# Keys and values of an attention layer made a stage earlier, and the attention step written anew

## The edit

Keys and values of all heads and batches are made in the bitnet stage and kept in DRAM (`k_rows`, `v_rows`); attention loads them. In each bitnet tile t of batch b, PE makes the key products of pairs 2t and 2t+1 and the value products of the tile's 128 context rows (two groups of four pairs), each six fp32r matmuls of 512 columns, into one bank for keys and one for values. ACT copies keys out of PSUM, DVE values, SP stores both. The bank of the keys is also that of the turned q; the output has one bank where it had two. ACT and POOL split all weights of keys and values once at the start, and the context once per batch; only the query weights' halves still go through DRAM. DVE's `add_out` moves ahead of the row maximum, ACT's `copy_qT` ahead of gelu. The norm stage is gone: attention normalises the batch ahead within its steps. The query product becomes six fp32r matmuls. Both heads of a pair are taken together: a step has four blocks of two scores, four banks hold scores, and one bank serves the weighing of values and, one half after the other, the product with W0. POOL rounds and splits the loaded keys. W0 is loaded once.

```diff
--- bitnet: SP, DVE
+                def store_kv(b, t):
+                    sp.wait_ge(v_saved, 8 * b + 2 * t + 2)
+                    sp.dma_start(k.v_rows[bass.ds(b, 1), :, :, t, :]..., vs[:, t % 2, :, :]).then_inc(kv_out[t % 2], 16)
+                    sp.wait_ge(k_saved, 8 * b + 2 * t + 2)
+                    sp.dma_start(k.k_rows[bass.ds(b, 1), 2 * t:2 * t + 2, :, :]..., ks[:, t % 2, :, :]).then_inc(kv_out[t % 2], 16)
...
+                def save_v(b, t, g, first):
+                    dve.wait_ge(v_made, 8 * b + 2 * t + g + 1)
+                    if g == 0 and not (first and t < 2):
+                        dve.wait_ge(kv_out[t % 2], 32 * (2 * b + t // 2))
+                    dve.tensor_copy(vs[:, t % 2, g, :], vp[:]).then_inc(v_saved, 1)
--- bitnet: PE
+                def product(bank, lhs, rhs, done):
+                    for n, (x, y) in enumerate(((0, 0), (0, 1), (1, 0))):
+                        for c in range(DC):
+                            last = pe.matmul(bank[:], lhs(x, c), rhs(y, c), start=..., stop=...)
+                    last.then_inc(done, 1)
...
                         if not (first and t < 3):
                             second_product(n - 3, (t - 3) % NT, first)
+                        make_v(b, w, t, 0, first)          # waits v_saved of the one before
+                        if not last and t == 3:
+                            pe.wait_ge(qT_ready, b + 2)
+                        make_k(b, w, t, 0, first)          # waits k_saved of the one before
                         if not (first and t < 2):
                             turn(n - 2, (t - 2) % NT, first and t == 2)
+                        make_v(b, w, t, 1, first)
+                        make_k(b, w, t, 1, first)
--- bitnet: ACT
+                each_batch(act, lambda: (normalize(0), weights_hi(), context_hi(0, 0, True), copy_qT(0, True)), body, after)
--- attention: PE, one step
+                        scores(s, p, 0)
+                        if new: ... project_q(p2, w2)
+                        if old: turn(n - 2, 2)
+                        if older: output((p - 2) % PAIRS, s - 2, 1)
+                        scores(s, p, 1)
+                        if old: turn(n - 1, 3)
+                        scores(s, p, 2)
+                        turn(n, 0)
+                        if old: weigh_v(b1, p1, s - 1)
+                        if p in (5, 6) and not last: ... turn_xn(b + 1, p - 5, jp[:])
+                        scores(s, p, 3)
+                        turn(n + 1, 1)
+                        if old: output(p1, s - 1, 0)
...
+                def weigh_v(b, p, s):
+                    pe.wait_ge(a_copied, NT * (s + 1)); pe.wait_ge(b_copied, NT * (s + 1)); pe.wait_ge(x_added, 2 * s)
+                    for g in range(2):
+                        for j in range(NT):
+                            for hd in range(2):
+                                last = pe.matmul(op[HALVES[hd], g * 2 * P:(g + 1) * 2 * P], v[:, p // GP_, j, at:at + HD],
+                                                 pT[p % 2][:, g, hd, j, :], start=(j == 0), stop=(j == NT - 1))
--- attention: ACT, one step
+                        exponents(n, 0); copy_turned(n - 2, 2, ...); copy_turned(n - 1, 3, ...)
+                        q_high(s + 1, 1 - u); exponents(n + 1, 1); copy_turned(n, 0, u, s); exponents(n + 2, 2)
+                        copy_o(s - 1); xn_high(...)  # p 5, 6
+                        exponents(n + 3, 3); copy_turned(n + 1, 1, u, s)
--- attention: DVE, one step
+                        row_max(n, 0); invert(n - 1, 3); copy_turned(n - 2, 2, ...); invert(n, 0)
+                        copy_turned(n - 1, 3, ...); add_out(..., s - 2, 1); row_max(n + 1, 1); row_max(n + 2, 2)
+                        # p 0, 1 token_stats; 2 mean_and_var; 3, 4 normalize (all of batch b+1)
+                        invert(n + 1, 1); copy_turned(n, 0, u, s); q_low(s + 1, 1 - u); row_max(n + 3, 3)
+                        invert(n + 2, 2); copy_turned(n + 1, 1, u, s); xn_low(...)  # p 5, 6
+                        add_out(..., s - 1, 0)
--- attention: POOL, one step
+                        divide(n - 1, 3); divide(n, 0); k_low(s + 1, 1 - u); divide(n + 1, 1)
+                        inverse_deviation(b + 1)  # p 2
+                        divide(n + 2, 2); k_high(s + 2, u)
--- build
-                norm_phase(nc, k, "n2", d=d, ctx_halves=(hi, lo))
-                attention_phase(nc, k, d, hi, lo)
+            attention_phase(nc, k, d)
```

More of the change, by code:

```diff
@@ L873, in _, with after @@
+                    if not last:
+                        sp.wait_ge(wc_lo, WS + b + 1)
+                        load_context(b + 1)
+                    for t in range(NT):
+                        store_kv(b, t)
+                    store_w_q(b)
+                def after():
+                    sp.wait_ge(halves_out, 32 * B)
+                    for n in range(2):
+                        sp.wait_ge(kv_out[n], 32 * (TT // 2))
+                each_batch(sp, before, body, after)
             @block.vector
@@ L1347, in _ @@
+                batches(sp, before, body, lambda: None)
             @block.tensor
             def _(pe):
[L1349 to L1360 removed]
@@ L1457, in after @@
[L1457 to L1464 removed]
+                    for c in range(DC):
+                        turn_xn(0, c, tp[c][:].rearrange("p j n -> p (j n)"))
+                    pe.wait_ge(xn_lo, DC)
+                    pe.wait_ge(wq_in, 16)
@@ L1466, in _ @@
+                def after():
+                    s, b, p = NSTEP - 1, B - 1, PAIRS - 1
+                    turn(NP - 2, 2)
+                    output(p - 1, s - 1, 1)
+                    turn(NP - 1, 3)
+                    weigh_v(b, p, s)
+                    output(p, s, 0)
+                    output(p, s, 1)
+                batches(pe, before, body, after)
             @block.scalar
             def _(act):
-                def hi(s, u, psum_ready, bank, dst, done, scale):
-                    act.wait_ge(psum_ready, s + 1)
-                    for hd in range(2):
-                        last = act.activation(dst[HALVES[hd], u, hd, :], jp[bank][HALVES[hd], :], ACT.Copy, scale=scale)
-                    last.then_inc(done, 1)
@@ new lines, in exponents @@
+                def exponents(n, m):
+                    for i, hd in enumerate((1, 0)):
+                        act.wait_ge(maxed, 2 * n + 1 + i)
+                        if not (isinstance(n, int) and n < 4):
+                            act.wait_ge(turned, 2 * (n - 4) + 1 + i)
+                        bank = (sA, sB)[hd][m % 2]
+                        act.activation(pr[:, m, hd, :], bank[:], ACT.Exp, bias=nmax[:, m, hd:hd + 1],
+                                       accum_out=sums[:, m, hd:hd + 1]).then_inc(exped, 1)
@@ L1515, in body @@
                             copy_o(s - 1)
+                        if p in (5, 6) and not last:
+                            xn_high(b + 1, p - 5, 1 - w, jp[:])
+                        exponents(n + 3, 3)
+                        copy_turned(n + 1, 1, u, s)
                 def after():
-                    copy_turned(NSTEP - 1, 1, TI - 2)
-                    copy_o(NSTEP - 1)
-                steps(act, before, body, after)
+                    s = NSTEP - 1
+                    copy_turned(NP - 2, 2, s % 2, s)
@@ L1617 @@
+                batches(pool, before, body, lambda: divide(NP - 1, 3))
 CAP = B * S + P
```

752 lines of the change are left out of this document (448 added, 304 removed).

## The computation

```python
# bitnet feed-forward on xn = layernorm(x), 256 -> 1024 -> 256
xq = round(xn * 127 / max|xn|) ...        # 8-bit tokens, ternary W1, W2
h = gelu(bitlinear(xn, W1, b1));  x += tanh(g) * bitlinear(h, W2, b2)

# softmax cross attention, 16 heads of 64, no mask; context is not normalised
qp  = einsum('btm,em->bte', layernorm(x), Wq)
kvp = einsum('btm,em->bte', context, Wkv)          # k and v of all heads
scores = einsum('bhid,bhjd->bhij', qh, k) * 64**-0.5
out = einsum('bhij,bhjd->bhid', softmax(scores), v)
x += tanh(g) * einsum('bte,de->btd', out, W0)
```

## Where the time went without the edit

| | us |
|---|---|
| median of 3 runs (lowest, highest) | 2091.67 (2090.8, 2097.71) |
| the profiled execution, its span | 2097.24, 2095.1 |
| start, normalisation, mLSTM | 0 to 243 |
| bitnet | 243 to 426 |
| norm stage | 426 to 471 |
| attention | 471 to 1645 |
| router, experts, combination | 1645 to 2095 |

### Profiler output for the unedited kernel

How to read it: one execution, slowest core, us unless ns; L and a number is a source line. 1 busy time by engine, 2 the same in 40 slices (tenths; PEclk the granted TensorE clock), 3 DMA queues, 4 the chain that set the end, 5 groups by cost and what they waited for, 6 DMA issues and landing times. The chain is left out here.

```text
span 2095.1 us, 36199 instructions
## 1 busy us (share of the span) xinstructions
PE 1759.3 (84%) x9340; PEld 1264.1 (60%) x9355; DVE 1375.5 (66%) x3212; ACT 1034.7 (49%) x2200; POOL 685.0 (33%) x843
## 2 busy tenths in 40 slices
PE   6578356638999999999999999999999652999990
PEld 3468333425666666666666666666666441888880
DVE  5467588875777777777777777777777573443345
ACT  1344277735666666666666666666666221222220
POOL 2033256552333333332333333333323274222220
PEclk9777578859999999999999999999999755999995
DMA  6443001123222222222222222222222144222217
GB/s 242 85 123 101 5 30 41 40 86 89 75 73 75 73 75 75 75 66 69 71 75 75 73 75 73 75 75 75 66 69 68 44 154 165 66 70 70 70 61 247
DMA packets 119875, 173.53 MB, mean 83 GB/s; under 512 B 13920, under 2 KB 77792, under 8 KB 119584
## 3 DMA queue, kind: packets, MB, share of 16 engines
q1 hardware_dynamic: 108560, 151.17, 25.3%
q0 software_dynamic: 6480, 17.74, 2.3%
q10 hardware_dynamic: 4800, 4.20, 0.6%
HBM read 112.00 MB, written 27.43 MB: 67 GB/s over the span
## 5 line engine op out<-in xcount | busy, mean ns | idle before, releaser
L1604 POOL TENSOR_SCALAR at_probs<-at_probs,at_inverse_sums 128x512 f32<-128x512 f32 x512 | 356.6, 697 | 806.5 <-DVE at_inverse_sums L1540 799.0
L1478 ACT ACTIVATE at_probs<-at_scores,at_neg_max 128x512 f32<-128x512 f32 x512 | 352.8, 689 | 406.3 <-DVE at_neg_max L1536 403.1
L1536 DVE TENSOR_REDUCE at_neg_max<-at_scores 128x1 f32<-128x512 f32 x512 | 351.4, 686 | 263.6 <-PE at_scores L1397 259.6
L1404 PE MATMUL at_turned<-ident,at_probs 128*128 128x128 f32 x2048 | 306.5, 272 | 1.8 <-ACT at_probs_T L1484 1.3
L1404 PEld LDWEIGHTS at_turned<-ident,at_probs 128*128 128x128 f32 x2048 | 254.6, 140 | 70.9 <-POOL at_probs L1604 2.2
L1396 PE MATMUL at_scores<-at_k_hi_twice,at_q_stack 128*128 128x512 f32 x512 | 263.2, 514 | 4.3 <-ACT at_probs L1478 2.5
L1415 PE MATMUL at_out<-at_probs_T,at_v 128*64 128x512 f32 x1024 | 249.2, 608 | 0.8 <-issue 0.8
L1397 PE MATMUL at_scores<-at_k_lo_twice,at_q_stack 128*128 128x512 f32 x512 | 202.2, 395 | 0.0
L1396 PEld LDWEIGHTS at_scores<-at_k_hi_twice,at_q_stack 128*128 128x128 f32 x512 | 96.5, 188 | 133.6 <-ACT at_probs L1478 105.8
L1359 PE MATMUL at_proj<-ctx_hi,at_w_kv_halves 128*128 (+1 forms) x512 | 171.9, 416 | 1.0 <-DVE at_q_stack L1529 1.0
L1545 DVE COPY at_probs_T<-at_turned 128x512 f32<-128x512 f32 x256 | 172.0, 672 | 1.1 <-PE at_turned L1404 1.1
(11 more groups left out here) (263 smaller groups left out, 3194.3 us busy)
## 6 DMA issues: line engine op xcount, KB each, us to landing
at_w_kv_halves<-w_halves SPq DMA_DIRECT2D x65, 512.0 KB, 3.4
at_k_hi_twice<-at_k_hi_twice SPq DMA_DIRECT2D x128, 128.0 KB, 2.3
at_k_lo_twice<-at_k_lo_twice SPq DMA_DIRECT2D x128, 128.0 KB, 2.3
ex_rows<-expert_in SPq DMA_DIRECT2D x72, 128.5 KB, 2.1
at_w_q<-in_w_qkv SPq DMA_DIRECT2D x65, 128.0 KB, 2.2
gate_raw_weights<-M_rows SPq DMA_DIRECT2D x16, 512.0 KB, 6.0
at_w<-in_w SPq DMA_DIRECT2D x64, 128.0 KB, 2.0
x_res<-in_x SPq DMA_DIRECT2D x8, 512.0 KB, 4.8
```

What stands on the lines that cost most here:

```text
L1404: last = pe.transpose(tp[i % 2][:, j, :], pr[:, i % 4, j * P:(j + 1) * P], k.ident[:])
L1478: act.activation(pr[:, i % 4, :], sp_[i % 2][:], ACT.Exp, bias=nmax[:, i:i + 1], accum_out=sums[:, i:i + 1]).then_inc(exped, 1)
L1536: dve.tensor_reduce(nmax[:, i:i + 1], sp_[i % 2][:], AX.X, ALU.max, negate=True).then_inc(maxed, 1)
L1604: pool.tensor_scalar(pr[:, i % 4, :], pr[:, i % 4, :], rinv[:, i:i + 1], 1.0, ALU.mult, ALU.mult).then_inc(normed, 1)
```

## A guess before measuring

PE's sum bounds attention, while no engine is full in the bitnet stage. Bitnet +114, norm stage and start-up -44, 63 steps -202, last step -2 sum to -134 us: 2091.7 to 1958 us, range 1922 to 2022.

## Measured

The kernel now needs 7.8% less time.

The changed kernel takes 1929.81 us (median of 4 runs, 1928.71 to 1934.07), against 2094.30 us for the kernel before, run beside it (2090.8 to 2097.71, 4 runs). The ratio is 0.9218, with a 95% interval of 0.9195 to 0.9242. That is 164 us less, where the prediction had 134 less: 1958 us, with 1922 to 2022 as the range. The profiled execution took 1934.07 us, its span 1932.3 us.

A forecast was written before the change was run, and what follows sets the result against it.

The forecast's parts named there:

- main case: Whole kernel: the forecast of 1958 us, with 1935 to 1980 us as its own band; chance 0.50.
- the floor: Rival: PE never waits in either stage, 30.4 us a bitnet batch and 14.5 us a step, 1926 us; chance 0.17.
- What leaves a step: Attention step: key and value products, value turn, float32 excess and a seam go: 1.27, 1.30, 0.44, 0.33, 0.15 us.
- the merging of the two weighings: Attention step: weighing the values in one block instead of two saves one seam, about 0.15 us.
- Turning the input in the step: Attention: 8 transposes of 0.14 us per batch of eight steps turn the normalised input, adding 0.14 us a step.
- What slips, 0.15 us a step: Attention: allowance for waits on other engines' queues, 0.15 us added to 14.60, giving 14.75 us a step.
- The walk through the queues: Attention step: four queues followed with PE at its sum; turns have about 1 us in hand, weighing 0.8, output 0.9.
- The bitnet stage: PE becomes the bound at 7.6 us a tile, 33.0 us a batch; with a late start the stage grows 114 us.
- The walk through the banks: Bitnet stage: single product banks make PE wait for DVE's copies, 33.0 us a batch against PE's own 30.4.
- Queue order binds: Rival, attention: shared bank or DVE's in-order waits replace PE as bound; 16.0 us a step, 2037 us; chance 0.15.
- Bank chain or a clock of 0.84: Rival, bitnet stage: late DVE copies or granted clock 0.84 give 9.6 us a tile, +43 us, 2001 us; chance 0.15.
- PE at 1.2 GHz: Rival, bitnet stage: PE at 1.2 GHz throughout, 15.2 us work per tile, +243 us, 2201 us; chance 0.03.

The follow-up runs named there:

- its own experiment: Changed kernel with the query product back in float32, two matmuls on the high halves alone: 1949.93 us, ratio 0.9309 to the kernel before.
- the head-by-head kernel: Changed kernel with scores and turns issued head by head in three of four places of a step: 1934.97 us, ratio 0.9234 to the kernel before.
- the lighter scores: Changed kernel with scores made from the high key half alone, 8 of 16 score matmuls a step left out: 1838.20 us, ratio 0.8783 to the kernel before.
- the kernel with one matmul in six: Changed kernel with each bitnet-stage key and value product made by one of its six matmuls: 1880.91 us, ratio 0.8974 to the kernel before.

## Afterwards

### Why the prediction was right, and by how much it was off

It forecast the direction, each stage's sign and the mechanism: PE's sum sets the step, and PE becomes the bound of the bitnet stage. The time came out 28 us below it, below its main case's own band and near the floor that it had given 0.17. One of the signs that it named missed: a step of 14.6 to 14.9 us, where the mean is 14.32. The terms, in its order:

**What leaves a step.** The prediction took 3.49 us out of a plain step (without the turning of the input). The traces have 3.87: 18.01 (1003.99 to 1022.00) against 14.14. Block by block, before against after: products 2.60 to 0 (predicted 2.57), the turn of values 0.44 to 0 (0.44), the float32 product 0.32 by its own experiment (0.33). The mis-sized term is the merging of the two weighings, put at 0.15. The rows of the kernel before have a second seam of it, ahead of each weighing:

```profile
1014.50 0.59 PEld L1404 LDWEIGHTS at_turned<-ident,at_probs 128*128 128x128 f32 x4
1015.26 0.20 PEld L1415 LDWEIGHTS at_out<-at_probs_T,at_v 128*64 128x64 f32 x4 [0.17 <-issue]
```

Four turns ahead of a weighing take 0.76 us, not the 0.56 of other places, and there were two such places where now is one. So merging gives 3.74 - 3.60 = 0.14 inside the weighing and 0.20 ahead of it: 0.34. The two output products gave 0.10 more (1.62 to 1.52), and 0.07 is spread over scores and turns. My own first explanation, cheaper seams between scores and turns, is what the head-by-head kernel refuted. This split is read from slots, and merging was not tried by itself. A slot is not quite a price: six such matmuls had slots of 1.27 and 1.33 us before and cost 1.40 us when they were doubled. So up to 0.2 us of what stands here under merging, outputs and the rest may belong to the twelve product matmuls that left.

**Turning the input in the step.** Predicted 1.12 us a batch; the two longer steps add 1.04 to 1.07 in the kernel with the loop written out. Right.

**What slips, 0.15 us a step.** Nothing slips in a plain step: the doubled query product cost all of its time, and the lighter scores gained nearly all of theirs (1.69 of 1.71 us). The term should have been 0 there. The walk through the queues had given a slack of 0.8 to 1 us, and the lighter scores show 1.7 or more.

**What was missing.** The branch back of a loop with 16 steps in its body, where before it had 2: the two long steps are 3.7 us over plain each in this profile, 7.5 us with the clock's share, which went against the larger gains. Together: 63 x 0.38 and 63 x 0.15 less, 7.5 more, is -26, of the 27 us by which attention beat the forecast. That these larger errors partly cancelled was luck.

**The bitnet stage** was 289.0 us against 297. PE became the bound, as forecast. The walk through the banks gave 9.1, 8.4, 7.4 and 8.2 us for the tiles of a batch; the trace has 8.74, 7.77, 7.77 and 8.21. The first tile's wait for the addition and the fourth tile's turning of q are there; the second tile's late copy is not. PE's own sum of a tile was 7.6 with the turning of q in it, 30.4 a batch; it came out at 7.88 with it (7.77 without), 31.5 a batch. Its bitnet work takes 2.0 us and not 2.25, but the four products take 5.73 and not 5.2. So a batch of 32.5 us, forecast 33.0, is again two errors of opposite sign: waits of 1.0 us where the walk had 2.6, and a sum of PE larger by 1.1. The first value product came 23.6 us after the stage's start, forecast 26.8: weights landed 8.5 us in, where the guess between 8.7 and 21.6 was 14. Of these 5.5 us only 3.2 reached the product, because POOL was rounding tokens until 260.7 us and began its five differences then.

**The norm stage and the start-up** took 14.2 us, forecast 14.4. **The last step with its drain** took 25.7 us, forecast 27.3.

**The rivals.** *Floor*: its attention step of 14.5 us was not low enough (14.32), its batch of 30.4 us too low (32.5); its sum of 1926 us came out nearest by two errors of opposite sign, which is luck. *Queue order binds*: excluded by the doubled query product. *Bank chain or a clock of 0.84*: the chain is 1.2 us a tile below PE's sum, and the granted clock was 1.00 with PE busy for 97% of the time. It was 0.88 in the kernel with one matmul in six, where PE waited for the copies. The warning of the Trainium skill, TensorE: Matmul & The Clock Gate, section "A second HAM failure mode: psum-queue depth-cycling", did not come true for the bitnet stage of the changed kernel (1.00); the kernel with one matmul in six, whose PE idles briefly between groups on its banks, agrees with it in direction. *PE at 1.2 GHz*: the granted clock was 0.61 from 263 to 280 us, in the first tile, and 1.00 from 280 us to the end of the stage.

**DVE beside POOL.** Of DVE's 32 normalisings none took more than 0.412 us, so the stall of 3.40 us for four that the earlier trace rows showed did not return. But none of them fell beside an instruction of POOL, so whether DVE would still stand for one is not tested here.

### What to carry to other kernels

Where one engine's sum sets a loop and another stage leaves that engine idle, work that is moved there gives back its full time at the one place, and at the other it costs only what the idle time does not cover: here 32 x 5.73 = 183 us of products made the bitnet stage 106 us longer. Read both from the slots between weight loads, seams included, and look at each occurrence of a block, since the same four turns took 0.56 us at one place and 0.76 at another. Before counting waits on top, double or drop a piece of work and see whether all of it shows. And a loop body that grows can bring a cost at its branch back that no wait names; look at the granted clock behind such a gap too.

### What the runs showed of the hardware

- A branch back in a loop of 16 attention steps left PE idle for about 2 us. In one profile the granted clock then fell to 0.51 for some 3 us while PE was busy, and the steps took 3.7 us more than plain ones; in the changed kernel's other profile it stayed at 1.00, and they took 2.0 and 2.5 us more. In the bitnet stage's loop of eight tiles, and in the two-step loop of the kernel before, the steps behind a branch are like the others. The Trainium skill, Runtime: NRT & Kernel Launch, section "Instruction fetch mechanics", says that a taken branch whose target is outside the fetched window has to wait for it; that the gap went when the loop was written out agrees. That the gap is the fetch, and not another cost of the branch, was not tried by itself.
- With PE busy for 194.4 of 200 us in the bitnet stage, the granted clock stayed at 1.00; with PE busy for 126.6 of 180 us and waiting for copies, it was 0.88 on average.
- Halving the columns of a weighing matmul from 512 to 256, with twice the loads, cost 0.02 us in 14.1.
